# Loading a group's expert sums at a wait count taken from the routing plan, with an unrolled final stage

**Profiler page.** The page is one execution under the profiler, slowest core; times in us unless marked ns, Lnnn a source line. Parts: engine busy times, 40 slices in busy tenths (PEclk is TensorE's granted clock), DMA queues, the critical chain, the costliest instruction groups (busy, mean ns, idle before and its releaser), DMA issues.

```text
span 1750.1 us, 31886 instructions
## 1 busy us (share of the span) xinstructions
PE 1539.2 (88%) x11161; PEld 1000.7 (57%) x11162; DVE 1066.3 (61%) x1892; ACT 673.9 (39%) x1072; POOL 581.8 (33%) x534
## 2 busy tenths in 40 slices
PE   2533999999999999999999999999999999999920
PEld 1212667667566666566666666766666665666610
DVE  6767776676676686487577576643455544443436
ACT  3124533533443533443453443333444444333314
POOL 2232224224233233232332322410343444444327
PEclk8766999999999999999999999999999999999965
DMA  8002101102101201201210211152456555655566
GB/s 360 1 0 72 34 29 59 61 30 73 39 26 61 62 25 48 69 28 41 78 30 17 79 55 40 62 185 75 69 127 131 126 132 115 130 128 108 121 178 230
DMA packets 71295, 145.88 MB, mean 83 GB/s; under 512 B 17936, under 2 KB 17936, under 8 KB 69648
## 3 DMA queue, kind: packets, MB, share of 16 engines
q1 hardware_dynamic: 52416, 103.13, 18.2%
q0 software_dynamic: 18768, 41.24, 12.0%
HBM read 91.32 MB, written 53.02 MB: 82 GB/s over the span
## 4 chain that ended last, share of the span: by engine, by line
PE 60%; DVE 15%; DMA 13%; issue 6%; POOL 2%; ACT 2%; POOLq 0%; DVEq 0%; ACTq 0%; SPq 0%
PE bank L1022 16%; PE bank L1024 15%; PE bank L1023 15%; DMA ffn_rows<-work,tok 12%; PE bank L1442 3%; PE bank L1443 3%; PE bank L1444 3%; DVE work L854 2%; DVE work L837 2%; PE bank L1031 2%; DVE work L742 1%; PE bank L1452 1%; DVE expert_w L760 1%; DVE expert_w L729 1%; DVE expert_max L944 1%
## 5 line engine op out<-in xcount | busy, mean ns | idle before, releaser
L1022 PE MATMUL bank<-work,expert_w 128*128 128x256 f16 (+1 forms) x1792 | 534.2, 298 | 33.7 <-ACT expert_w L648 17.4
L1023 PE MATMUL bank<-work,expert_w 128*128 128x256 f16 (+1 forms) x1792 | 534.1, 298 | 0.0
L1024 PE MATMUL bank<-work,expert_w 128*128 128x256 f16 (+1 forms) x1792 | 533.8, 298 | 0.0
L1442 PE MATMUL bank<-expert_w,work 128*128 (+1 forms) x781 | 259.6, 332 | 3.6 <-DVE work L1393 2.4
L1443 PE MATMUL bank<-expert_w,work 128*128 (+1 forms) x781 | 259.2, 332 | 0.0
L1444 PE MATMUL bank<-expert_w,work 128*128 (+1 forms) x781 | 259.2, 332 | 0.0
L1022 PEld LDWEIGHTS bank<-work,expert_w 128*128 128x128 f16 x1792 | 176.4, 98 | 114.0 <-issue 20.2
L1023 PEld LDWEIGHTS bank<-work,expert_w 128*128 128x128 f16 x1792 | 176.4, 98 | 77.9 <-issue 4.6
L1024 PEld LDWEIGHTS bank<-work,expert_w 128*128 128x128 f16 x1792 | 176.4, 98 | 64.2 <-issue 4.8
L1285 POOL DMA_INDIRECT ffn_rows<-work,tok x71 | 120.4, 1695 | 257.1 <-DVE work L1399 119.0
L688 ACT ACTIVATE expert_w<-bank,w_inv 128x256 f32<-128x256 f32 x176 | 82.5, 469 | 191.1 <-PE bank L1024 191.0
(11 more groups left out here) (187 smaller groups left out, 2416.1 us busy)
## 6 DMA issues: line engine op xcount, KB each, us to landing
expert_w<-w_gate_up_in SPq DMA_DIRECT2D x32, 352.0 KB, 3.1
work<-w_gate_up_in SPq DMA_DIRECT2D x8, 1408.0 KB, 6.9
work<-x_in SPq DMA_DIRECT2D x8, 1024.0 KB, 7.5
x_rows<-work SPq DMA_DIRECT2D x8, 1024.0 KB, 4.3
xn_rows<-work SPq DMA_DIRECT2D x8, 1024.0 KB, 4.4
ffn_rows<-expert_w SPq DMA_DIRECT2D x32, 256.0 KB, 2.1
expert_w<-ffn_rows SPq DMA_DIRECT2D x8, 1024.0 KB, 6.7
expert_w<-w_down_main_in SPq DMA_DIRECT2D x16, 256.0 KB, 2.6
```

Source lines behind the costliest of these rows:

```text
L1022: nc.tensor.matmul(bank, left[0], right[0], start=first, stop=False)
L1023: nc.tensor.matmul(bank, left[0], right[1], start=False, stop=False)
L1024: return nc.tensor.matmul(bank, left[1], right[0], start=False, stop=last)
L1442: nc.tensor.matmul(bank, left[0], right[0], start=first, stop=False)
```

**Old kernel.**

| what | value |
|---|---|
| time, median of 3 (lowest to highest) | 1746.05 us (1745.47 to 1754.25) |
| the profiled execution's own time | 1752.23 us |
| its span | 1750.1 us |
| PE busy | 1539.2 us (88%) |
| DVE busy | 1066.3 us (61%) |
| ACT busy | 673.9 us (39%) |
| POOL busy | 581.8 us (33%) |
| chain that ended last | PE 60%, DVE 15%, DMA 13%, issue 6% |
| `ffn_rows<-work,tok` (the scatter-adds) in that chain | 12% |

**Reference program.**

```python
x = x + _layernorm(_L0_attn_ref(_layernorm(x), W_qkv, W_out))
x = x + _layernorm(_L0_ffn_ref(_layernorm(x), ...))

def _moe_forward(x, ...):                      # 8 experts, 2 per token
    shared = silu(x @ sh_gate_w.T) * (x @ sh_up_w.T) @ sh_down_w
    top_v, top_i = top_k(softmax(x @ router_weight.T), 2)    # weights normalised to sum 1
    out = sum over e of (silu(gate_e) * up_e @ down_e.T) * combine[:, e]
    return out + sigmoid(x @ shared_gate_w.T) * shared
```

**Patch.** The running count of each expert's tokens is kept after every group. From it the plan works out, for each group, how many scatter-adds must be done before no later one holds a token of that group: all tiles of the first seven experts, plus the tiles of the last expert up to this group's count. SyncE reads that number (times 16) into a register and waits for it before it loads the group; the single wait for all 71 is gone, and half of the `x2` loads stand between the sum loads. The final stage is unrolled over the 8 groups, its small buffers have three places instead of two, statistics run two groups ahead, and GpSimd adds two of the four residual tiles of every group (before: two and three in turn).

```diff
+                        nc.vector.tensor_copy(counts[:, bass.ds(n - 1, 1), :].rearrange("p o e -> p (o e)"), run[:])
...
+                then(nc.vector.tensor_tensor(per_group, counts[:], place[:, EXPERTS - 1:EXPERTS, :].to_broadcast(EE), ALU.mult),
+                     s_plan)
+                then(nc.vector.tensor_reduce(held_by_last[:], per_group, AX_X, ALU.add), s_plan)
...
+            def complete():
+
+                then(nc.vector.tensor_tensor(over_g, held_by_last[:].unsqueeze(2).to_broadcast([P, GROUPS, TOK_TILES]),
+                                             full[:].unsqueeze(1).to_broadcast([P, GROUPS, TOK_TILES]), ALU.is_gt), s_plan)
+                then(nc.vector.tensor_reduce(tiles_g[:], over_g, AX_X, ALU.add), s_plan)
+                then(nc.vector.tensor_scalar(tiles_g[:], tiles_g[:], ends[:, EXPERTS - 2:EXPERTS - 1], 16.0, ALU.add, ALU.mult),
+                     s_plan)
+                then(nc.vector.tensor_copy(complete_i[:], tiles_g[:]), s_plan)
+                dve.sem_inc(s_complete, 1)
...
-            for u in range(ROUND):
-                sp.wait_ge(s_ey, 2 * TOK_TILES + u // 2)
-                x2_load(1, 1, u)
-
-        def sync_final(sp):
-            sp.wait_ge(s_ey, SLOT_TILES)
-            sp.wait_ge(s_acc, 1)
+            sp.wait_ge(s_complete, 1)
             for n in range(GROUPS):
+                whole_sums = sp.value_load(complete_i[0:1, n:n + 1], min_val=16, max_val=SLOT_TILES * 16)
+                sp.wait_ge(s_scd, whole_sums)
                 if n >= 2:
                     sp.wait_ge(s_fin_acc[n % 2], n // 2 * 16)
+                alone(sp, "sp")
                 sp.dma_start(rows_of(acc, n), group_of(ffn_g, n % 2, n // 2)).then_inc(s_fin_acc[n % 2], 16)
+                for u in range(2 * n, min(2 * n + 2, ROUND)):
+                    sp.wait_ge(s_ey, 2 * TOK_TILES + n)
+                    x2_load(1, 1, u)
...
-            pool.wait_ge(s_scd, SLOT_TILES * 16)
-            pool.sem_inc(s_acc, 1)
...
-        POOL_ADDS = (2, 3)
+        POOL_ADDS = 2
...
             pool.wait_ge(s_fin_x2, TOK_TILES * 16)
-            final_steps(pool.Fori, make_rstd, lambda n, b: None, residual)
+            make_rstd(0)
+            make_rstd(1)
+            for n in range(GROUPS):
+                residual(n)
+                if n + 2 < GROUPS:
+                    make_rstd(n + 2)
...
             dve.wait_ge(s_fin_x2, TOK_TILES * 16)
-            final_steps(dve.Fori, measure, shifts, residual)
+            measure(0)
+            measure(1)
+            for n in range(GROUPS):
+                shifts(n)
+                if n + 2 < GROUPS:
+                    measure(n + 2)
+                residual(n)
```

More of the change, by code:

```diff
@@ L228, in build_program @@
         place = part(wk, "plan", EXPERTS * EXPERTS).rearrange("p (k e) -> p k e", e=EXPERTS)
+        per_group = picked[:, 0:GROUPS, :]
+        over_g = mine.rearrange("p n e -> p (n e)")[:, 0:GROUPS * TOK_TILES].rearrange("p (g n) -> p g n", g=GROUPS)
         hp = [pair(wk, 3, I_MOE) for _ in range(2)]
@@ L245, in build_program @@
         assert FIRST_HALF * GT * D <= 2 * EXP and BATCH * GT * D <= EXP and at["final"] <= SH_END
-        ident = sb("ident", [P, P])
+        ident = sums[0][:, 0, 0:P]
         ident16 = sb("ident16", [P, P], F16)
@@ L292, in build_program @@
         tok_w = tok[:].bitcast(F32)
-        shift = sb("shift", [P, 2, GT])
+        shift = sb("shift", [P, KINDS, GT])
+        counts = sb("counts", [P, GROUPS, EXPERTS])
+        held_by_last, tiles_g = sb("held_by_last", [P, GROUPS]), sb("tiles_g", [P, GROUPS])
+        complete_i = sb("complete_at", [P, GROUPS], I32)
         banks = [ctx.enter_context(nc.psum_tensor(f"bank{i}", [P, 512], F32)) for i in range(8)]
@@ L353, in build_program @@
         s_zero, s_ids, s_scat, s_idxfree = sem("lists_zeroed"), sem("ids_ready"), sem("scattered"), sem("idx_free")
-        s_plan, s_planned = sem("plan_step"), sem("planned")
+        s_plan, s_planned, s_complete = sem("plan_step"), sem("planned"), sem("completion_known")
         s_rows, s_ffn = sem("rows_complete"), sem("shared_rows_complete")
@@ L953, in body @@
                         plan()
+                        complete()
                     if name == "split":
@@ L1142, in build_program @@
             "e_hidden_hi", "e_hidden_lo", "hidden_T", "hidden_T_out", "e_down", "e_out"))
-        s_scd, s_yfree, s_acc = sem("scatter_done"), sem("y_free"), sem("sums_complete")
+        s_scd, s_yfree = sem("scatter_done"), sem("y_free")
         s_fin_x2, s_fin_acc = sem("final_x2_in"), [sem(f"final_sums_in{b}") for b in range(2)]
@@ L1221, in sync_final @@
                 if n >= 2:
                     sp.wait_ge(s_fin_acc[n % 2], n // 2 * 16)
+                alone(sp, "sp")
                 sp.dma_start(rows_of(acc, n), group_of(ffn_g, n % 2, n // 2)).then_inc(s_fin_acc[n % 2], 16)
-            def store(n, b, i, h, m):
-                for done, adds, a in ((s_fin_p, POOL_ADDS, 0), (s_fin, DVE_ADDS, POOL_ADDS[b])):
-                    sp.wait_ge(done, added(adds, b, i))
+                for u in range(2 * n, min(2 * n + 2, ROUND)):
+                    sp.wait_ge(s_ey, 2 * TOK_TILES + n)
+                    x2_load(1, 1, u)
@@ L1228, in store, with sync_final @@
+        def sync_final(sp):
+            for n in range(GROUPS):
+                rows = rows_of(x2_of(n), x2_at(n))
+                for done, adds, a, z in ((s_fin_p, POOL_ADDS, 0, POOL_ADDS), (s_fin, GT - POOL_ADDS, POOL_ADDS, GT)):
+                    sp.wait_ge(done, n * adds + adds)
                     alone(sp, "sp")
-                    sp.dma_start(group_of(out_g, b, i)[:, a:a + adds[b]], rows_of(x2r[h], m * 2 + b)[:, a:a + adds[b]])\
-                        .then_inc(s_fo, 16)
-            final_groups(sp.Fori, store)
+                    sp.dma_start(group_of(out_g, n % 2, n // 2)[:, a:z], rows[:, a:z]).then_inc(s_fo, 16)
@@ L1233, in sync_final @@
             sp.wait_ge(s_fo, 32 * GROUPS)
-        POOL_ADDS = (2, 3)
[L1236 to L1265, removed]
+            sp.wait_ge(s_scd, SLOT_TILES * 16)
+        POOL_ADDS = 2
+        def x2_of(n):
+            return x2r[n // FIRST_HALF]
+        def x2_at(n):
+            return n % FIRST_HALF
         def rows_of(buffer, n):
@@ L1317, in pool_experts, with make_rstd, residual @@
                 step(j, j)
-            pool.wait_ge(s_scd, SLOT_TILES * 16)
-            pool.sem_inc(s_acc, 1)
         def pool_final(pool):
-            def make_rstd(n, b, i):
+            def make_rstd(n):
+                r = n % KINDS
                 pool.wait_ge(s_fag, n * GT + GT)
-                nc.gpsimd.tensor_tensor(ve[:, b, :], mv[:, b, :, 1], eps_x[:], ALU.add).then_inc(s_fve, 1)
+                nc.gpsimd.tensor_tensor(ve[:, r, :], mv[:, r, :, 1], eps_x[:], ALU.add).then_inc(s_fve, 1)
                 pool.wait_ge(s_fve, n + 1)
-                nc.gpsimd.tensor_tensor(rstd[:, b, :], ve[:, b, :], mhalf[:], ALU.pow).then_inc(s_frs, 1)
-            def residual(n, b, i, h, m):
-                for t in range(POOL_ADDS[b]):
+                nc.gpsimd.tensor_tensor(rstd[:, r, :], ve[:, r, :], mhalf[:], ALU.pow).then_inc(s_frs, 1)
+            def residual(n):
+                for t in range(POOL_ADDS):
                     pool.wait_ge(s_fz, n * GT + t + 1)
-                    rows = row_tile(x2r[h], m * 2 + b, t)
+                    rows = row_tile(x2_of(n), x2_at(n), t)
                     nc.gpsimd.tensor_tensor(rows, row_tile(acc, n, t), rows, ALU.add).then_inc(s_fin_p, 1)
             pool.wait_ge(s_fin_x2, TOK_TILES * 16)
-            final_steps(pool.Fori, make_rstd, lambda n, b: None, residual)
+            make_rstd(0)
[4 more added lines that the diff above has]
+                    make_rstd(n + 2)
         def act_experts(act, split_high):
@@ L1369, in act_final @@
         def act_final(act):
[L1370 to L1377, removed]
+            for n in range(GROUPS):
+                r = n % KINDS
+                act.wait_ge(s_fnm, n + 1)
+                for t in range(GT):
+                    rows = row_tile(acc, n, t)
+                    nc.scalar.activation(rows, rows, ACT.Identity, scale=rstd[:, r, t:t + 1], bias=shift[:, r, t:t + 1])\
+                        .then_inc(s_fz, 1)
         def vector_experts(dve, split_low):
@@ L1416, in vector_final, with measure @@
         def vector_final(dve):
-            def measure(n, b, i):
-                dve.wait_ge(s_fin_acc[b], i * 16 + 16)
+            def measure(n):
+                r = n % KINDS
+                dve.wait_ge(s_fin_acc[n % 2], n // 2 * 16 + 16)
+                if n >= KINDS:
+                    dve.wait_ge(s_fz, (n - KINDS) * GT + GT)
                 for t in range(GT):
-                    nc.vector.bn_stats(st[:, b, t, :], row_tile(acc, n, t)).then_inc(s_fst, 1)
+                    nc.vector.bn_stats(st[:, r, t, :], row_tile(acc, n, t)).then_inc(s_fst, 1)
                 dve.wait_ge(s_fst, n * GT + GT)
```

(21 more changed lines are left out.)

**Forecast.** The serial scatter-adds, then a serial final stage, were taken to set the end. Gains of 13, 7 and 2 us less 8 for contention give 14, with a point of 15: 1731 us, range 1720 to 1741.

**Effect.** Change in run time: -0.44%.

Eight runs of each kernel gave 1741.07 us (1737.01 to 1746.52) after and 1748.16 us (1745.47 to 1754.25) before; the ratio is 0.9956, 95% interval 0.9943 to 0.9969. That is about 7 us, half of what was forecast, and just outside the forecast range. The profiled execution took 1743.32 us with a span of 1741.5 us.

The account below looks back on a forecast made before the run.

Parts of the forecast that it names:

- direction: Whole kernel: faster by over 0.5% at chance 0.86, within 0.5% at 0.11, slower at 0.03.
- contention: Last scatter-adds: 8 MB of sums moving beside them cost slightly over 1 us per 1 MB load, about 8 us.
- What releases the first shift: Final stage's start: POOL, done with its last scatter issue after 1.55 us, lets the first shift come 13 us earlier.
- The ring of the final stage: Eight shifts of the final stage: with POOL's root out of the cycle, about 5.0 us per group, 7 us less.
- The tail: After the last shift: two fewer queued POOL adds save about 2 us of the 11.3 us remaining there.
- The sum: Whole kernel: 22 us gained less 8 is 14 us, with a point of 15 for loads that slip between scatters.
- The way to the other side: Scatter-adds and final stage: each load delays a scatter nearly 3 us, period stays 6 us, 1755 us; slower 0.03.

**Why the prediction was half right: direction and contention right, POOL's release missed.**

The kernel became 7.1 us faster (1748.16 to 1741.07); forecast were 15. The whole gain comes from the rewritten final stage (statistics two groups ahead, two GpSimd adds in every group; no run separates the two), and the early loads of the sums, which give the change its name, took half of it back: with that stage kept and the loads put back behind the last scatter-add the kernel took 1733.93 us, 13.9 less than the kernel before (1747.81 in those runs). They took it back through two costs, longer scatter-adds and a pause of GpSimd that they laid bare. The profiles place only part of this in the final stretch: from the start of the eighth-last scatter-add to the end it is 113.8 us before, 103.1 with the change and 100.3 with the loads put back. So 2.8 of the 7.1 us between the last two lie there; the rest lies ahead, where the two kernels do the same work, and stays open.

- **What releases the first shift: wrong, and this step failed.** The forecast said that GpSimd is through with its last scatter issue 1.55 us after it begins, and that a root of 1.3 us and the first shift follow. In the trace GpSimd stood still for 7.36 us between that issue and the first small addition of the final stage. It is the return from its all-reduce to ordinary tensor operations: the same pause of about 7 us stands behind the all-reduces at the start of the kernel, MODIFY_POOL_CONFIG records stand ahead of it at each of these places, and one tiny addition put 535 us earlier, into a wait for token lists, took these records and the pause away from the end and brought the time to 1733.3 us, 7.8 us less than the change. The rest of the step held: without the pause the first shift came 2.96 us after the last scatter issue began, and 3.04 was forecast. The Trainium skill, "GPSIMD Engine Reference", section "Instruction dispatch", says that the first call to freshly loaded code costs about 6 us with no instruction in the profile to show for it; the trace shows such a gap behind MODIFY_POOL_CONFIG records, here of 7.36 us and so longer than that figure; what the records load no trace shows. In the kernel before, all but about 1 us of the pause was hidden behind the last landing, the first load of sums and the first measurement: there the same tiny addition made no difference clear of noise (1747.66 against 1747.81 us). The profile before showed 13.17 us of "issue" at that operation, which was taken for plain waiting.
- **Contention: right in sum, wrong in kind.** Slightly over 1 us for each of eight loads, 8 us in all, was forecast. From the eighth-last scatter-add to the last it took 51.9 us against 44.1, so 7.8 us. But it did not come evenly: the first group was loaded after its count, at 1649.11, and the next only at 1664.86, since it had to wait for two more scatter-adds; seven loads then fell into 26 us with the DMA 99% busy, and three scatter-adds took 7.6 to 8.9 us instead of 4.8. Most of the extra time passed before a scatter-add's first packet moved, 4.7 to 5.2 us after its issue began instead of 2.1. That the sum came out as forecast is in part luck; with the pause moved the same stretch took 53.3 us.
- **The ring of the final stage: right, a little better.** Forecast were 5.0 us a group, measured 4.66 against 6.05 before. Part of the surplus is the shift itself, 0.15 us instead of 1.22: it no longer starts in the same moment as a GpSimd addition, which is the likely reason, though no run tests it.
- **The tail: right, a little better.** 8.2 us after the last shift, forecast 9.3, before 11.3.
- **The sum.** 13 + 7 + 2 less 8 is 14; the missed pause makes it 6.6, and 7.1 was measured. That these two are so close is in part luck. In the profiles the first shift came 5.7 us sooner after the start of the last scatter-add, the ring gave 9.7 and the tail 3.1, and the scatter-adds took 7.8 back, together 10.7 us, and 3.6 us of it did not reach the medians; no run shows why.
- **The way to the other side** had each load cost nearly 3 us and the period stay at 6 us. Three scatter-adds were stretched by that much and more, the others hardly, and the period fell, so it did not come.

What the early loads are worth once the pause is out of the way stays open: 1733.3 us with them and 1733.93 us without, intervals of the ratio to the kernel before 0.989 to 0.9931 and 0.9892 to 0.9934. Counted from the eighth-last scatter-add to the end, the profiles have 97.1 and 100.3 us, which would be 3 us for the early loads, from one execution each.

**What to carry to other kernels.**

Work that starts early beside a serial chain of DMAs lengthens that chain: count what the chain loses against what the wait behind it was worth, here 8 to 10 us against the 13 us by which the first shift comes sooner after the last scatter-add's start once the pause is gone (2.96 us instead of 16.08). When a wait is taken off the path, ask what else had been going on behind it: here an "issue" gap on GpSimd at the first ordinary operation after an all-reduce was a cost that had been hidden. The timeline does not name it, but the view of that operation's line lists its MODIFY_POOL_CONFIG records, and one tiny operation put into an earlier wait paid it for nothing.

**What was not expected of the hardware.**

The change between GpSimd's all-reduce and its ordinary tensor operations takes 5.8 to 6.1 us one way and 6.7 to 7.5 us back at the start of the five profiled kernels, shows in the timeline as idle time with no releaser, and was put off as long as only copies and indirect DMAs followed: from the all-reduce at 1126.70 to 1691.96, 565 us. A four-column shift on VectorE took 0.13 to 0.17 us where no 128x512 GpSimd addition started beside it and 1.22 us where one of 1.24 us started in the same moment. An accumulating scatter of 256 KB took 4.8 us alone and up to 8.9 us beside a 1 MB load, and most of the difference passed before its first packet moved.
